# Graph network and expert layer on one core: the layer norm's scales and low halves spread over three engines

**Profile.** The page is one execution under the profiler, slowest core; times in us unless marked ns, Lnnn a source line. Parts: engine busy times, 40 slices in busy tenths (PEclk is TensorE's granted clock), DMA queues, the critical chain, the costliest instruction groups (busy, mean ns, idle before and its releaser), DMA issues. The chain is left out here.

```text
span 2877.0 us, 32604 instructions
## 1 busy us (share of the span) xinstructions
PE 1799.2 (63%) x9046; PEld 1102.7 (38%) x9047; DVE 1440.0 (50%) x4225; ACT 694.1 (24%) x1116; POOL 1707.7 (59%) x1690
## 2 busy tenths in 40 slices
PE   0054434645645665555655566767688688979985
PEld 0022222323322333233332333334588465657663
DVE  8865532446215522452254222324466377867885
ACT  6800000100001000100010011111466455545543
POOL 1266666665664666666656666664155466767775
PEclk9967667776867778777777788878755799989997
DMA  7633356433552356335524543222465322031220
GB/s 238 216 105 105 104 167 194 134 106 110 191 185 84 119 175 202 102 117 163 180 86 128 166 141 89 85 85 66 154 208 174 105 79 78 24 119 45 89 84 19
DMA packets 186690, 361.08 MB, mean 126 GB/s; under 512 B 47285, under 2 KB 111115, under 8 KB 186502
## 3 DMA queue, kind: packets, MB, share of 16 engines
q0 software_dynamic: 69152, 185.00, 21.5%
q1 hardware_dynamic: 115206, 172.60, 18.7%
q10 hardware_dynamic: 2144, 1.05, 0.1%
HBM read 291.08 MB, written 71.92 MB: 126 GB/s over the span
## 5 line engine op out<-in xcount | busy, mean ns | idle before, releaser
L794 POOL DMA_INDIRECT halves<-table,halves x1240 | 1186.6, 957 | 720.4 <-issue 368.5
L885 PE MATMUL e_sums<-halves 128*128 128x256 f16 x1920 | 337.3, 346 | 381.9 <-issue 239.4
L1102 DVE SCALAR_TENSOR_TENSOR nodes<-e_sums,above,nodes 128x256 f32 (+1 forms) x161 | 77.5, 481 | 704.7 <-remote 503.6
L885 PEld LDWEIGHTS e_sums<-halves 128*128 128x128 f16 x1920 | 229.1, 122 | 497.4 <-issue 425.2
L1769 POOL TENSOR_TENSOR x_midl<-x_midf,x_midh 128x512 f16<-128x512 f32 x200 | 297.2, 1512 | 104.1 <-ACT x_midh L1903 99.7
L923 PE MATMUL e_tally<-w1f,counts 128*128 128x512 f16 x490 | 164.3, 480 | 278.7 <-DMA w1f<-table 211.6
L1008 ACT ACTIVATE e_hT<-e_up 128x1024 f32<-128x1024 f32 (+1 forms) x25 | 25.1, 1005 | 1128.9 <-remote 833.0
L945 PE MATMUL e_up<-e_hT,W1s 128*128 128x512 f32 (+1 forms) x400 | 213.3, 692 | 92.7 <-ACT e_hT L1008 40.2
L1166 DVE TENSOR_TENSOR counts<-counts,e_tally 128x490 f32 x220 | 160.5, 729 | 214.8 <-issue 79.5
L1859 PE MATMUL x_down<-halves,x_midh 128*128 128x256 f16 x1472 | 248.6, 277 | 17.1 <-DVE x_yb L1996 15.0
L1835 PE MATMUL x_up<-x_xTh,halves 128*128 128x512 f16 (+1 forms) x800 | 233.2, 370 | 3.0 <-ACT x_midh L1903 3.0
(11 more groups left out here) (208 smaller groups left out, 2743.7 us busy)
## 6 DMA issues: line engine op xcount, KB each, us to landing
w1f<-table SPq DMA_DIRECT2D x120, 512.0 KB
halves<-table,halves POOLq DMA_INDIRECT x1240
slot_rows<-halves SPq DMA_DIRECT2D x64, 268.0 KB
x_row<-slot_rows SPq DMA_DIRECT2D x32, 536.0 KB, 7.2
table<-halves SPq DMA_DIRECT2D x25, 512.0 KB, 3.1
counts<-in_x SPq DMA_DIRECT2D x24, 512.0 KB, 4.9
r_xin<-in_x SPq DMA_DIRECT2D x24, 512.0 KB
out<-r_row SPq DMA_DIRECT2D x24, 512.0 KB
```

What stands on the lines that cost most here:

```text
L794: pool.indirect_dma_start(got[:, r, t, :], None, table.rearrange("p h d -> (p h) d"), bass.IndirectOffsetOnAxis(ap=idx[:, h, r * GT + t:r ...
L885: ins = nc.tensor.matmul(sums[:, place, 0:D], hot[:, place, t, :], got[:, r, t, half * D:(half + 1) * D], start=(t == 0 and half == 0), st ...
```

**Starting point.**

| | before |
|---|---|
| median of 3 runs | 2884.99 us (2877.94 to 2890.2) |
| profiled execution, its own time | 2878.81 us |
| its span | 2877.0 us |
| TensorE busy | 1799.2 us (63%) |
| VectorE busy | 1440.0 us (50%) |
| ScalarE busy | 694.1 us (24%) |
| GpSimd busy | 1707.7 us (59%) |
| last low half of the layer norm ends | 113.4 us |
| first gather starts | 118.2 us |
| first product of the edge sums starts | 141.25 us |

**Reference program.**

```python
def reference(x, src, dst, ...):                       # x 12500 x 256, 200000 edges
    def _L0_gnn_ref(node_feats, src, dst, eps, W1, b1, W2, b2, gamma, beta):
        neigh = jax.ops.segment_sum(node_feats[src], dst, num_segments=n)
        h = (1.0 + eps) * node_feats + neigh
        h = jax.nn.relu(h @ W1 + b1) @ W2 + b2
        ...                                            # batch norm over the nodes
    x = x + _L0_gnn_ref(_layernorm(x, axis=-1), src, dst, ...)
    x = x + _L0_ffn_ref(_layernorm(x, axis=-1)[None], ...)[0]   # 8 experts with a capacity
    return x

def _layernorm(x, axis=-1, eps=1e-05):
    m = jnp.mean(x, axis=axis, keepdims=True)
    v = jnp.var(x, axis=axis, keepdims=True)
    return (x - m) / jnp.sqrt(v + eps)
```

**Change tried.** VectorE scales the first tile (or the first two) of each quad and ScalarE the other ones: `by_vector(j)` is 1, 2, 1, 2, 1 for the five places of the ring. ScalarE makes the high halves of all four tiles as before. GpSimd makes the low halves of three tiles, VectorE that of the fourth. Loads and stores wait for both. Of the first loads, that of the third quad goes ahead of the edges' indices, and that of the fourth between the targets and the sources.

```diff
+        LOW = 3
+
+        def by_vector(j):
+            return 1 + j % 2
...
             def load(q, j, rnd):
                 if not (isinstance(rnd, int) and rnd == 0):
                     sp.wait_ge(s_xn, q - R5 + 1)
+                    sp.wait_ge(s_first, q - R5 + 1)
...
             def store(q, j, rnd):
                 sp.wait_ge(s_lo, q + 1)
+                sp.wait_ge(s_lofirst, q + 1)
                 sp.dma_start(table[:, at(q, QT), :], pair[:, j, :, :]).then_inc(s_tab[j], 16)
...
-            for q in range(2):
+            for q in range(3):
                 load(q, q, 0)
             sp.wait_ge(s_pad, 2)
             sp.dma_start(dsti[:, 0:EFULL], dst).then_inc(s_dst, 16)
             sp.dma_start(dsti[0:ETAIL, EFULL:EFULL + 1], dst_tail).then_inc(s_dst, 16)
+            load(3, 3, 0)
             sp.dma_start(src_all[:, 0:EFULL], src).then_inc(s_src, 16)
             sp.dma_start(src_all[0:ETAIL, EFULL:EFULL + 1], src_tail).then_inc(s_src, 16)
-            for q in range(2, R5):
-                load(q, q, 0)
+            load(4, 4, 0)
...
+            def low(q, j, rnd):                        # GpSimd
+                pool.wait_ge(s_hi, q + 1)
+                rows = quad_rows(q).rearrange("p t d -> p (t d)")[:, 0:LOW * D].rearrange("p (t d) -> p t d", d=D)
+                nc.gpsimd.tensor_tensor(pair[:, j, 0:LOW, D:2 * D], rows, pair[:, j, 0:LOW, 0:D],
+                                        ALU.subtract).then_inc(s_lofirst, 1)
+
+            for q in range(R5):
+                low(q, q, 0)
             pool.wait_ge(s_ends, 1)
             nc.gpsimd.partition_all_reduce(most[:, :], ends[:, :], P, RMAX).then_inc(s_most, 1)
+            with pool.Fori(1, NQ // R5) as it:
+                for j in range(R5):
+                    low(it * R5 + j, j, it)
...
             def parts(q, j, rnd):                      # ScalarE
                 act.wait_ge(s_rst, q * 2 + 2)
-                for t in range(QT):
+                for t in range(by_vector(j), QT):
...
+                act.wait_ge(s_first, q + 1)
                 wait_count(act, s_xn, q + 1, normed)
                 nc.scalar.activation(pair[:, j, :, 0:D], quad_rows(q), ACT.Identity).then_inc(s_hi, 1)
...
             def norm(q, j, rnd):                       # VectorE
...
+                wait_count(dve, s_rst, q * 2 + 2, scaled, 2)
+                for t in range(by_vector(j)):
+                    ins = nc.vector.tensor_scalar(nodes[:, at(q), t * D:(t + 1) * D].rearrange("p a d -> p (a d)"),
+                                                  xin[:, j, t, :], rsl[:, j, t:t + 1], off[:, j, t:t + 1],
+                                                  ALU.mult, ALU.add)
+                ins.then_inc(s_first, 1)
 
             def low(q, j, rnd):                        # VectorE
                 dve.wait_ge(s_hi, q + 1)
-                nc.vector.tensor_tensor(pair[:, j, :, D:2 * D], quad_rows(q), pair[:, j, :, 0:D],
+                rows = quad_rows(q).rearrange("p t d -> p (t d)")[:, LOW * D:QT * D].rearrange("p (t d) -> p t d", d=D)
+                nc.vector.tensor_tensor(pair[:, j, LOW:QT, D:2 * D], rows, pair[:, j, LOW:QT, 0:D],
                                         ALU.subtract).then_inc(s_lo, 1)
```

More of the change, by code:

```diff
@@ L304 @@
     s_lo: object
+    s_lofirst: object
     s_self: object
@@ L364, in stage_norm @@
         s_stat, s_var, s_std, s_rst, s_xn = sem("n_stat"), sem("n_var"), sem("n_std"), sem("n_rst"), sem("n_xn")
-        s_hi, s_lo = sem("n_hi"), sem("n_lo")
+        s_hi, s_lo, s_first, s_lofirst = sem("n_hi"), sem("n_lo"), sem("n_first_s"), sem("n_lofirst")
         s_ends, s_most, s_rng, s_rows, s_kept = sem("n_ends_s"), sem("n_most_s"), sem("n_rng"), sem("n_rows"), sem("n_kept")
         s_plan = sem("n_plan")
+        LOW = 3
+        def by_vector(j):
+            return 1 + j % 2
         def quad_rows(q):
@@ L474, in norm_vector @@
             stat_seen = counter(dve, "n_stat_seen", R5 + 1)
+            scaled = counter(dve, "n_scaled", 2 * R5)
             link = [0]
@@ L643, in norm_vector @@
             dve.sem_inc(s_plan, 1)
-        return Norm(norm_sync, norm_gpsimd, norm_scalar, norm_vector, s_tab, s_kept, s_lo, s_self, s_plan, s_id)
+        return Norm(norm_sync, norm_gpsimd, norm_scalar, norm_vector, s_tab, s_kept, s_lo, s_lofirst, s_self, s_plan, s_id)
 def stage_edges(nc, norm, halves, table, rows_of, targets, buf, ident, nodes, plan, stats, w1f, w2f, W1, W2, W1s, W2s, b1s,
@@ L988, in _ @@
                 act.wait_ge(norm.s_lo, NQ)
+                act.wait_ge(norm.s_lofirst, NQ)
                 act.wait_ge(norm.s_self, 1)
@@ L1053, in _ @@
                 dve.wait_ge(s_init, 1)
+                dve.wait_ge(norm.s_lofirst, NQ)
                 for q in range(OWN, NQ):
```

**Predicted.** ScalarE, VectorE and the DMA engines were all taken to run close to the 3.4 us quad pace. Gains of 5 and 3 us minus 1 us gave 7 us off the stage: 2885 minus 7 is 2878 us, range 2867 to 2889 us.

**Effect.** Slower: a run takes 0.69% more time than it did.

The changed kernel took 2904.71 us (median of 21 runs, 2885.03 to 2925.24) against 2886.82 us (21 runs, 2870.37 to 2896.2) for the kernel before. The ratio is 1.0069, with a 95% interval of 1.0048 to 1.009: 14 to 26 us slower, by the median before.

What follows compares the result with a forecast made beforehand.

Steps and rivals of the forecast that it cites:

- ScalarE loses 1.4 scales, 0.8 us a quad: Layer norm, first 113 us: the change takes 1.4 scales (0.8 us) per quad off ScalarE, which spent 3.7 us.
- VectorE falls to about 3.0 us a quad: Layer norm: VectorE, at 3.5 us a quad, loses about 0.9 us of low half and gains 0.4 us of scales.
- GpSimd needs about 2.4 us and stays under the period: Layer norm: GpSimd's 768 columns a quad take about 2.4 us, under the quad's period of about 3.4 us.
- GpSimd is idle there: Layer norm: GpSimd has no work in this stage and so can take 768 columns of each quad.
- The transfers leave about 0.25 us a quad, and the third quad's wait is worth 3 us: Layer norm: DMA share lets 0.25 us go on twenty quads, 5 us; VectorE's 3.72 us wait mostly goes, 3 us.
- The last quad's low half costs 1 us more: End of the layer norm: the last quad's low half takes 2.4 instead of 1.2 us, minus 1 us.
- The whole program moves by what the stage moves: Behind the layer norm: gathers begin behind its last store, so the program moves forward by 7 us; nothing else shortens.
- The way to the slower side: Layer norm: VectorE and GpSimd hinder each other, GpSimd takes 4 us, period 4.2 us, about 2905 us; chance 0.07.

**Why the prediction was wrong.**

It was forecast that the layer norm would end 7 us sooner and the program would take 2878 us; it took 2904.71 us, 0.7% more than the kernel before. The main cause is that VectorE's scales and small products of factors, and now and then a low half, stand still while GpSimd's subtraction runs. These three groups took 48.7 us in the layer norm, 47.8 us with GpSimd's reduction over the partitions moved behind all its subtractions, and 28.2 us with the subtraction cut to three columns too. The distance from one quad (four tiles of 128 rows) to the next, the pace, rose from 3.44 to 3.96 us for this; with the subtraction cut to three columns alone it was 3.08 us, and the last low half ended 16.5 us sooner than with the change. The second cause is GpSimd's reduction, which came to lie between its subtractions: it stopped them for 17 us and starved the loads. Moved behind them, the last low half ended 10.9 us sooner, and with GpSimd's subtractions begun only behind it, from the ninth quad on, 11.5 us sooner.

The parts add up to the 15.8 us by which the layer norm became longer. With the subtraction cut to three columns and the reduction at the end its last low half ended at 100.3 us, 13.2 us sooner than in the kernel before (3.7 us of them came with the new order of the loads alone). The whole subtraction with the reduction at the end made that 118.2 us, 17.9 us for what VectorE is held up. The reduction in the middle made it 129.2 us, 10.9 us for the stop. Moving the reduction to the end only shifted most of its price, for there VectorE's plan of the edge sums waited for it, and the first product of the edge sums started 0.9 us sooner than with the change. With GpSimd begun late it started 11.9 us sooner and was still 4.1 us behind the kernel before.

- **ScalarE loses 1.4 scales, 0.8 us a quad.** This held: 65 scales of 0.593 us in place of 100. But it then stood idle for VectorE, 9.4 us before its scales and 4.9 us before its high halves.
- **VectorE falls to about 3.0 us a quad.** This step failed: the sum priced VectorE's instructions as if GpSimd did not run beside them. The columns were priced a little low (a scale took 0.412 us undisturbed, against an estimate of 0.3 us), but undisturbed these instructions would still have come down from 35.3 us before to 28.2 us. They went up to 48.7 us, 0.8 us a quad over the undisturbed 28.2, which is all that moving three quarters of the low half had saved (1.224 less 0.419 us). The Trainium skill has this in SBUF — State Buffer, Who interferes with whom: a VectorE instruction with two inputs in SBUF contends with a GpSimd instruction that reads it, whoever starts first holds the shared port for its whole length, and one in a two-port mode contends as well, with `tensor_scalar` among those that can enter one. The traces agree, though no run here shows in which mode the scales ran: the product of 4 columns rose from 0.165 to 0.524 us, the scales of 256 from 0.412 to 0.705 us, and the statistics, with one input, stayed at 0.412 us.
- **GpSimd needs about 2.4 us and stays under the period.** It needed 1.573 us. The price came from eight subtractions of 512 columns that took 12.62 us, 1.58 us each, and of the 200 of that line half took 1.206 us or less. And it was the wrong question: what counted was not whether GpSimd keeps up, but what stands still while it runs.
- **GpSimd is idle there.** This step failed too. It was true of GpSimd's time and not of the order of its work, and the stop stands in no term of the sum. The reduction's change of configuration was reached at 3.8 us before and at 39.9 us after, 5.63 us passed before the reduction started and 7.01 us behind it. Moved behind all low halves, the reduction still had 5.64 us ahead of it, but VectorE's wait for loads fell from 12.5 to 2.4 us. The Trainium skill, GPSIMD Engine Reference, Instruction dispatch, states about 6 us (5.95 measured) for the first call of a freshly loaded kernel; by 5.63, 5.64 and 6.20 us in the runs here the traces agree. The 7.01 us behind it were measured in the changed kernel and not explained.
- **The transfers leave about 0.25 us a quad, and the third quad's wait is worth 3 us.** Both were about right. With the subtraction cut to three columns and the reduction moved to the end the transfers were busy 0.99 of the middle, the pace was 3.14 us (0.30 less) and the last low half ended 13.2 us ahead of the kernel before. So the sum of 7 us was below what the change would have given the stage undisturbed. The order of the loads alone brought 3.7 us in the stage, and no difference in the total that could be measured.
- **The last quad's low half costs 1 us more.** It took 1.69 us on GpSimd where VectorE had taken 1.23 us, about 0.5 us more.
- **The whole program moves by what the stage moves.** For the change this held: 15.8 us at the last low half, 16.1 us at the first product, 14 to 26 us in the total.
- **The way to the slower side** was named, with 2905 us, but its mechanism was another: GpSimd was to be the slower one, at 4 us. It took 1.573 us and held up VectorE, and with the reduction's stop, which was not thought of, the time came to 2904.71 us. That this is close to 2905 us is luck.

What stays open: the totals of the experiments do not follow the stage to the microsecond. With three columns and the reduction at the end the first product starts 2.8 us sooner than in the kernel before and the total is 5 to 25 us lower; with the scales back on ScalarE the product starts 11.8 us later and the total is 14 to 30 us higher. The rest of the program behind the first product was 2736 us in the one profile of the kernel before and 2712 to 2750 us in the others, but these are single executions and of several chips: the kernel before took 2868.06 us by the median on the chip of the runs with the reduction moved, with three columns, with both and with the load order alone, and 2886.82 and 2886.88 us beside the others. In the runs with three columns the other low halves were zero, which may matter there; it was not tried.

**What to carry to other kernels.**

Before work goes from VectorE to an idle GpSimd, list what VectorE runs meanwhile: an instruction with two inputs in SBUF, and here a float32 scale too, is held up if it comes while GpSimd's subtraction runs, however small it is. So give VectorE at that time only what kept its length here (the statistics, the aggregates, the reciprocal), or leave the work where it was. Look also at the order in which GpSimd's queue comes to an instruction that needs another configuration: put it ahead of the new work, where the 5.6 to 6.2 us that it took here pass unseen. Then measure the saving as the busy time of all of VectorE in the stage and not as that of the group that was moved.

**What the runs showed of the hardware.**

- GpSimd subtracted 768 float16 and float32 columns in 1.54 us, 2.0 ns a column, less than the 1.512 us for 512 columns (3.0 ns a column) that its subtraction in the last stage takes on average. There 1.142 us was the shortest and 1.206 us the median, about 2.2 and 2.4 ns a column.
- A VectorE product of 4 columns, 0.165 us alone, took up to 2.52 us when it started beside GpSimd's reduction (at 45.64 us in the changed kernel); it ended 1.8 us ahead of the reduction.
- GpSimd stood for 5.6 to 6.2 us between the change of its configuration and the reduction, in the middle and at the end of the stage alike, in the five kernels in which nothing hid it. Behind the reduction a fill and the gathers started at once (at most 0.2 us), and a loop of subtractions started 7.0 to 7.6 us late in three kernels.
